# Wide attention: one VectorE instruction normalises both rows of exponentials

## What was changed

GpSimd's multiplication of tile 0 and VectorE's of tile 1 are replaced by one VectorE `tensor_tensor` over both tiles, with the reciprocals broadcast along each row. TensorE waits for one semaphore in place of two ahead of its transposes.

```diff
                 def turn(n):
-                    pe.wait_ge(norm0_ready, n + 1)
-                    pe.wait_ge(norm1_ready, n + 1)
+                    pe.wait_ge(norm_ready, n + 1)
                     need(pe, (pt_even, pt_odd)[n % 2], n // 2)
...
-                    for s in range(2):
-                        n = 2 * m + s
-                        if m < M:
-                            g.wait_ge(rc_ready, n + 1)
-                            g.tensor_scalar(pn[:, n % 4, 0, :], pn[:, n % 4, 0, :], rs[:, n % 4, 0:1], None,
-                                            ALU.mult).then_inc(norm0_ready, 1)
...
                         if 0 <= n - 1 < 2 * M:
                             k = n - 1
                             v.wait_ge(rc_ready, k + 1)
-                            v.tensor_scalar(pn[:, k % 4, 1, :], pn[:, k % 4, 1, :], rs[:, k % 4, 1:2], None,
-                                            ALU.mult).then_inc(norm1_ready, 1)
+                            v.tensor_tensor(pn[:, k % 4, :, :], pn[:, k % 4, :, :],
+                                            rs[:, k % 4, :].unsqueeze(2).broadcast_to([P, TPB, S]),
+                                            ALU.mult).then_inc(norm_ready, 1)
```

More of the change, by code:

```diff
@@ L2631, in wide_attention @@
     sem = lambda n: c.sublayer_sem(pre + n)
-    (ct0, ct1, zeroed, gate_ready, qk_ready, hi_ready, lo_ready, n_ready, max_ready, p_ready, rc_ready, norm0_ready, norm1_ready,
+    (ct0, ct1, zeroed, gate_ready, qk_ready, hi_ready, lo_ready, n_ready, max_ready, p_ready, rc_ready, norm_ready,
      tr_ready, pt_even, pt_odd, pv_ready, o_ready, vp_ready, v_ready, po_ready, resid, st_ready, mv_ready, rstd_ready,
@@ L2635, in wide_attention @@
          "ctx_loaded0", "ctx_loaded1", "zeroed", "gate_ready", "qk_projected", "split_high", "split_low",
-         "scores_ready", "max_ready", "exp_ready", "recip_ready", "probs_normed0", "probs_normed1", "probs_turned", "probsT_even", "probsT_odd",
+         "scores_ready", "max_ready", "exp_ready", "recip_ready", "probs_normed", "probs_turned", "probsT_even", "probsT_odd",
          "pv_ready", "ctx_copied", "v_projected", "v_ready", "out_ready", "resid_ready", "ln_stats", "ln_mv",
```

## What the kernel has to compute

```python
q = (xn @ w_q).reshape(B, SQ, NUM_HEADS, DIM_HEAD)
k, v = jnp.split(context @ w_kv, 2, axis=-1)
...
scores = jnp.einsum('bhqd,bhkd->bhqk', q * SCALE, k)
attn = jax.nn.softmax(scores, axis=-1)
out = jnp.einsum('bhqk,bhkd->bqhd', attn, v).reshape(B, SQ, INNER)
out = out @ w_out + b_out
return out * jnp.tanh(gate[0])
```

## The kernel as it stood

| | before |
|---|---|
| time, median of 3 | 1425.82 us |
| the profiled execution | 1436.03 us, span 1434.1 us |
| TensorE busy | 1211.9 us (85%) |
| VectorE busy | 997.5 us (70%) |
| ScalarE busy | 797.5 us (56%) |
| GpSimd busy | 601.1 us (42%) |

### Its profile

The page is one execution under the profiler, slowest core; times in us unless marked ns, Lnnn a source line. Parts: engine busy times, 40 slices in busy tenths (PEclk is TensorE's granted clock), DMA queues, the critical chain, the costliest instruction groups (busy, mean ns, idle before and its releaser), DMA issues. The chain is left out here.

```text
span 1434.1 us, 28331 instructions
## 1 busy us (share of the span) xinstructions
PE 1211.9 (85%) x8716; PEld 993.6 (69%) x8716; DVE 997.5 (70%) x3087; ACT 797.5 (56%) x1861; POOL 601.1 (42%) x997
## 2 busy tenths in 40 slices
PE   3899969985599999998767888956938899789998
PEld 2677748875488888886655666635927777568886
DVE  5778746787487777776547787852347887687776
ACT  1356655662487777775522554632304566468886
POOL 7367831011265555554561011126065778422222
PEclk9999969997699999999886999977958999799999
DMA  3644156000475566552706543202046631052210
GB/s 70 113 68 57 27 183 172 1 1 1 103 192 148 147 149 150 145 144 69 127 11 97 92 72 48 32 12 55 30 77 111 112 54 25 10 87 62 55 42 15
DMA packets 105228, 113.50 MB, mean 79 GB/s; under 512 B 12913, under 2 KB 84841, under 8 KB 104953
## 3 DMA queue, kind: packets, MB, share of 16 engines
q1 hardware_dynamic: 103321, 108.09, 36.1%
q0 software_dynamic: 1760, 3.61, 1.3%
HBM read 32.47 MB, written 12.58 MB: 31 GB/s over the span
## 5 line engine op out<-in xcount | busy, mean ns | idle before, releaser
L2913 POOL TENSOR_SCALAR L_pn<-L_pn,L_rs 128x256 f32<-128x256 f32 x128 | 138.7, 1083 | 141.1 <-DVE L_rs L2931 137.6
L485 ACT ACTIVATE L_pt<-bank 128x384 f32<-128x384 f32 x256 | 122.4, 492 | 75.7 <-PE bank L355 74.3
L589 POOL TENSOR_SCALAR_AFFINE_SELECT L_pt<-L_pt 128x254 f32<-128x254 f32 x256 | 106.3, 415 | 79.7 <-ACT L_pt L485 78.2
L2866 ACT ACTIVATE L_pn<-bank,L_nm 128x256 f32<-128x256 f32 x256 | 120.0, 478 | 34.1 <-DVE L_nm L2961 33.4
L344 PE MATMUL bank<-L_k_stack,L_q_stack 128*128 128x192 f32 x512 | 125.1, 334 | 8.1 <-DVE L_mx L654 7.9
L2255 DVE TENSOR_TENSOR F_hl<-F_hs,F_hh 128x512 fp32r<-128x512 f32 x128 | 102.4, 826 | 35.7 <-ACT F_hh L2191 35.4
L2961 DVE TENSOR_REDUCE L_nm<-bank 128x2 f32<-128x512 f32 x128 | 87.9, 686 | 30.6 <-PE bank L2736 30.6
L1262 DVE TENSOR_REDUCE L_mx<-bank 128x2 f32<-128x512 f32 x128 | 85.2, 681 | 31.7 <-PE bank L962 31.1
L595 POOL TENSOR_SCALAR_AFFINE_SELECT L_pt<-L_pt 128x254 f32<-128x254 f32 x256 | 106.3, 416 | 0.0
L355 PE MATMUL bank<-L_q_stack,L_k_stack 128*128 128x192 f32 x512 | 101.9, 285 | 4.7 <-DMA L_q_stack<-L_sh 4.5
L344 PEld LDWEIGHTS bank<-L_k_stack,L_q_stack 128*128 128x128 f32 x512 | 93.2, 213 | 13.6 <-DVE L_mx L654 11.4
(11 more groups left out here) (462 smaller groups left out, 3705.2 us busy)
## 6 DMA issues: line engine op xcount, KB each, us to landing
L_stack<-L_parts SPq DMA_DIRECT2D x128, 192.0 KB, 3.1
L_stack<-L_parts SPq DMA_DIRECT2D x128, 128.0 KB, 2.9
L_q_stack<-L_parts SPq DMA_DIRECT2D x144, 64.0 KB
L_k_stack<-L_parts SPq DMA_DIRECT2D x144, 64.0 KB
expert_rows<-zrow SPq DMA_DIRECT2D x8, 1024.0 KB, 10.4
F_gb<-gate_rows SPq DMA_DIRECT2D x32, 256.0 KB, 3.9
L_k_stack<-ones SPq DMA_DIRECT2D x5, 832.0 KB
L_ct<-in_ctxT SPq DMA_DIRECT2D x32, 128.0 KB, 4.2
```

The lines of the kernel that those rows point to most:

```text
L485: act.activation(pt[:, n % PR, :, :], src, ACT.Exp, scale=scale).then_inc(p_ready, 1)
L589: g.affine_select(out=far, in_=far, compare_op=ALU.is_ge, fill=0.0, base=-1, pattern=[[WINDOW, TPB], [-1, P - 1]], channel_multiplier=1).t ...
L2866: act.activation(pn[:, n % 4, t, :], NPS[n % 2][:, t * S:(t + 1) * S], ACT.Exp, bias=nm[:, n % 4, t:t + 1], accum_out=sm[:, n % 4, t:t + 1 ...
L2913: g.tensor_scalar(pn[:, n % 4, 0, :], pn[:, n % 4, 0, :], rs[:, n % 4, 0:1], None, ALU.mult).then_inc(norm0_ready, 1)
```

## Measured

Change in run time: +0.53%.

The changed kernel took 1437.85 us (median of 20 runs, 1434.85 to 1444.77); the kernel before, with more runs beside it, 1430.9 us (20 runs, 1425.58 to 1439.46). The ratio is 1.0053, with a 95% interval of 1.004 to 1.0066: about 7.6 us slower (the two medians differ by 6.95). The profiled execution took 1440.34 us, with a span of 1438.4 us.

The account below looks back on a forecast made before the run. The prediction took TensorE to set the wide stage's pace, with VectorE having 20% to spare. New TensorE wait of 64 x 0.2 = 13 us, added to the time of the kernel before, gave 1438 us, 80% range 1424 to 1455.

Parts of the forecast that it names:

- GpSimd's 138.7 us are worth nothing off the path: Wide stage: removing GpSimd's halves, 1083 ns 128 times, shortens nothing by itself, as no transpose is seen waiting for GpSimd.
- VectorE's instruction grows by 330 to 470 ns: Wide stage: VectorE's 354 ns half becomes one 128x512 instruction of 684 to 826 ns, 42 to 60 us more work.
- The upper price: The 826 ns that rows of the same size and kind took in another stage, giving the growth of 470 ns.
- VectorE's spare time of about 58 us nearly holds the added work, not everywhere: Wide stage: VectorE's spare time, 0.2 x 288 us, partly forced, against 42 to 60 us more work, which nearly fits.
- It bites at the copy ahead of TensorE's transposes: Two norms, each grown by 0.33 us, delay the copy of the turned probabilities, whose bank TensorE's next transposes need.
- a slack of 0.51 us: Time between the copy's end at 503.62 and the start of TensorE's next transposes at 504.13, before the change.
- 0.15 to 0.25 us of new wait in a round on average, 64 x 0.2 = 13 us: New TensorE wait over the wide stage's 64 rounds; longer rounds with a value projection were to absorb it.
- that forced wait: VectorE's wait once per batch for the output projection, counted as part of its spare time of about 58 us.
- 1438 us: Forecast time of the whole changed kernel, with an 80% range of 1424 to 1455 us.
- The chance of 0.62 for slower by over 0.5%: Whole kernel: chance given to a slowdown above 0.5%, beside 0.33 for within 0.5% and 0.05 for faster by over 0.5%.

## Review

### Why the prediction was right, and where it was wrong

The main cause: VectorE became the slowest engine of the plain rounds, those without value projection, output projection or layer norm. Before, a plain round of two heads took TensorE 3.75 us and VectorE 3.31 us of work; now VectorE's instructions follow each other without a gap for 3.99 us, and TensorE's last plain round of each batch takes 3.99 us. TensorE pays in four waits a batch of eight rounds, each ahead of the transposes that need the bank which VectorE's copy frees (5.7 us in 24 waits, over 240 us of the stage); in the kernel before the profile lists no such wait. With GpSimd's half taken out and VectorE left as it was, eight rounds took 36.60 us, as before; with VectorE's full multiplication they took 37.61; with another 0.20 us of VectorE work in each round 38.46. 1.0 us a batch, eight times, agrees with the 7.6 us by which the kernel got slower (ratio 1.0053, 1.004 to 1.0066). About 0.7 us of it is paid because VectorE's rounds are too long, and 0.3 us is the delay of one copy.

**GpSimd's 138.7 us are worth nothing off the path: right.** The prediction said so because no transpose waited for GpSimd. Taking only GpSimd's half away gave a ratio of 0.9995 (0.997 to 1.0021).

**VectorE's instruction grows by 330 to 470 ns: right, at the lower end.** 692 ns against 354, a growth of 338; from start to start 0.61 us against 0.27. The upper price came from rows of another stage at 826 ns, which this stage does not show. The Trainium skill, "VectorE: DVE Perf Modes", section "Mode 2×_2P — use both read ports for one tensor", bears on the size: by it a fp32 `tensor_scalar` within SBUF reads through both ports and gets twice the rate of the plain mode, a `tensor_tensor` needs the second port for its second operand and stays at one. The traces come near that: `tensor_scalar` over 128x128 took 279 ns and over 128x256 354, 0.59 ns for one more column; `tensor_tensor` took 288 ns over 128x128 in another stage and 692 over 128x512 here, 1.05 ns for one more column, 1.8 times as much. Two `tensor_scalar` over the same data took 0.53 us against 0.61, and lowered eight rounds from 37.61 to 36.97 us.

**VectorE's spare time of about 58 us nearly holds the added work, not everywhere: right.** The loss was 8 us out of 43 us added (128 x 0.34).

**It bites at the copy ahead of TensorE's transposes: right as the place, short as the reason.** TensorE does wait there, 0.23 us in a plain round, and all four waits of a batch are at this place. But the prediction set a slack of 0.51 us against 2 x 0.33 us in one round, as if it were a matter of one delay. With VectorE's multiplication put behind the copy, which then starts 0.7 us earlier, the loss was gone (0.9983, 0.9955 to 1.001), but VectorE's round was also shorter, 3.86 us; with a small instruction added that filled it up to 4.05 us, the loss came back, first as a wait for late exponentials and then at the copy again (ratio 1.0058, 1.0034 to 1.0082). What counts is that 3.99 us of work don't fit into 3.75; the slack of a buffer only decides how many rounds pass before TensorE pays. One payment is a pure delay all the same: the round after the output projection, 4.47 to 4.77 us, where the layer norm's statistics stand ahead of the copy. That round went back to 4.46 us with the multiplication behind the copy, and stayed at 4.69 us with two shorter multiplications ahead of it.

**0.15 to 0.25 us of new wait in a round on average, 64 x 0.2 = 13 us: too large, and this is the step that failed.** It was 1.0 us in eight rounds, 0.126 a round, 8 us. Four rounds of eight pay, with 0.19 to 0.30 us each, and four pay nothing. Once in a batch VectorE waits up to 3.2 us for the output projection; there it makes up its lag, and it takes until the second plain round before TensorE feels it again. The prediction named that forced wait as spare time that was lost; it is what pays the lag off. It also let the rounds with a value projection absorb the cost: of the four in a batch two pay nothing, one pays 0.25 us and one, the round after the output projection, 0.30 us.

**1438 us: hit by luck, as two errors cancel.** The sum started from 1425.8 us, the median of three runs, and added 12.8; over 20 runs the kernel before took 1430.9 us, 5.1 more, and the change added about 7.6, 5.2 less. The range of 1424 to 1455 us left room for a gain as well. The chance of 0.62 for slower by over 0.5% was neither borne out nor refuted: the ratio of 1.0053 has that line inside its interval.

### What to carry to other kernels

Before moving work onto an engine, add up the start-to-start times of all its instructions in one round of the pipeline and compare the sum with the slowest engine's round, for the shortest kind of round and not for the mean of the stage: 80% busy was no room, because the plain rounds had 0.44 us and got 0.68. Taking work off an engine that nobody waits for buys nothing. If the move is wanted all the same, the order within the full engine and the form of the instruction matter: with the multiplication of the even half behind VectorE's copy and split the kernel took 1430.46 us (ratio 0.9983, 0.9955 to 1.001) and with two `tensor_scalar` in place of the one `tensor_tensor` 1431.11 us (0.9998, 0.9968 to 1.0027), both level with the kernel before within these intervals. By the trace the first still costs 0.1 us in eight rounds and the second 0.4.

### What the runs showed of the hardware that was not expected

An instruction that waits for the result of the one just before it on VectorE started later: the multiplication 0.19 us after its reciprocal's start, an independent copy 0.08 us. Putting independent work between them took 0.13 us off a round of 3.99. The two instructions also differ in kind, and no run takes the dependence alone away.

GpSimd and VectorE slow each other. The layer norm's `tensor_scalar` over 128x128 took VectorE a median of 503 ns before the change, and 342 with GpSimd's multiplication gone; with only GpSimd's half taken out it took 344, and with GpSimd work put back on a spare tile 504. Here is the instruction in the kernel before:

```profile
L2997 DVE TENSOR_SCALAR L_xn<-x_res,L_mv,L_rstd x16: 341/503/544, 449.2 to 682.9; 128x128 f32<-128x128 f32 x16
```

and in the changed one (after the count: minimum, median and maximum in ns):

```profile
L2991 DVE TENSOR_SCALAR L_xn<-x_res,L_mv,L_rstd x16: 340/342/346, 442.3 to 682.5; 128x128 f32<-128x128 f32 x16
```

In the other direction a GpSimd multiplication of 128x256, put beside VectorE's new instruction, took 1418 ns, against 1083 beside the old one. The growth of 335 ns is as long as that of VectorE's instruction, 338 ns. In that kernel GpSimd's multiplications (two in the second line) begin 0.06 us after VectorE's:

```profile
522.94 0.69 DVE L2969 TENSOR_TENSOR L_pn<-L_pn,L_rs 128x512 f32<-128x512 f32 x1
523.00 2.82 POOL L2914 TENSOR_SCALAR L_spare<-zrow,ones 128x256 f32<-128x256 f32 x2 [1.17 <-DVE L_rs L2932]
```

The Trainium skill, "SBUF — State Buffer", section "SBUF: two separate sides", says that the two share a port pair under an exclusive lock, which whoever starts first holds for its whole instruction; a VectorE instruction takes it in a two-port mode, or when it has two SBUF inputs and GpSimd's reads SBUF. The trace agrees: the later GpSimd multiplication grew by the whole growth of VectorE's, and VectorE's, which began first, took 700 ns beside it and 692 without it. It agrees in kind where GpSimd began first: in the kernel with the multiplication behind the copy and a small VectorE instruction added, the VectorE multiplication that met GpSimd's work took this long, where the median is 691 ns:

```profile
537.92 1.24 DVE L2973 TENSOR_TENSOR L_pn<-L_pn,L_rs 128x512 f32<-128x512 f32 x1
```

GpSimd's addition to the residual ran there from 537.88 for 0.73 us, starting just before it.
